# First layer's table of a four-layer graph network: relation products replaced by basis products and a constant coefficient matrix

### What is the reference?

```python
def _L0_gnn_ref(h, src, dst, rel_type, norm, bases, w_comp):   # 32 relations, 8 bases
    weight = jnp.einsum('rb,bio->rio', w_comp, bases)          # (32, 256, 256)
    xw = jnp.einsum('ni,rio->nro', h, weight)                  # the "table": (6250, 32, 256)
    msg = xw[src, rel_type] * norm
    out = jax.ops.segment_sum(msg, dst, num_segments=h.shape[0])
    return jax.nn.relu(out)

x = _layernorm(x + _L0_gnn_ref(x, src, dst, edge_type_32, edge_weight1, bases, w_comp), axis=-1)
# ... three more layers: 16 relations with gates, attention with 8 heads, 20 relations
```

### What does the change do?

Setup no longer makes the relation weights, and loads x, the bases and the coefficients early. One phase, layer0, replaces weights, splits and passes. For each of 49 windows it multiplies x with the 8 bases (4 banks of 6 matmuls), stores the result to `xb_dram`, loads it back so that the 128 partitions hold 16 nodes times 8 bases, and multiplies each such block with a constant block-diagonal matrix of coefficients (16 banks of 3 matmuls: high by high, high by low, low by high). ScalarE and VectorE take turns at emptying the 16 banks. The table's rows stand in another order, so `idx` is worked out by seven operations in setup. The removed functions are in the kernel above; the core of the rest:

```diff
-    table = nc.dram_tensor("table", (NWIN * P, R0 * D), F32).ap()
-    w0_dram = nc.dram_tensor("w0_dram", (R0, D, D), F32).ap()
+    table = nc.dram_tensor("table", (NW1 * P, R0 * D), F32).ap()
+    xb_dram = nc.dram_tensor("xb_dram", (NW1 * P, BASES * D), F32).ap()
...
+        raw_bases = W[:, 2 * 2 * BW:2 * 2 * BW + 2 * BW].rearrange("p (c n) -> p c n", c=2)
+        b_high = W_r[:, 0:2 * BW].rearrange("p (c n) -> p c n", c=2)
+        b_low = W_r[:, 2 * BW:4 * BW].rearrange("p (c n) -> p c n", c=2)
+        l_xb = W[:, 4 * BW:5 * BW]
+        l_table = A[:, 0:JS * D].rearrange("p (j c) -> p j c", c=D)
+        l_S = [A[:, JS * D:JS * D + BW], A[:, JS * D + BW:JS * D + 2 * BW], W[:, 5 * BW:6 * BW]]
+        l_S_low = [A_r[:, JS * D:JS * D + BW], A_r[:, JS * D + BW:JS * D + 2 * BW], W_r[:, 5 * BW:6 * BW]]
+        l_S_high = [ring_r[:, :, :].rearrange("p s c -> p (s c)")[:, u * BW:(u + 1) * BW] for u in range(2)]
+        comb_raw = targets1[:, 0:4 * P].rearrange("p (q c) -> p q c", q=4)
+        comb_high = work_r[:, 0:4 * P].rearrange("p (q c) -> p q c", q=4)
+        comb_low = work_r[:, 1536:1536 + 4 * P].rearrange("p (q c) -> p q c", q=4)
...
-        PHASES = ([("setup", None), ("weights", p0[0])] + relational(p0, walk0)[:-1] + [("fused", walk0), ("gat", walk1)] +
+        PHASES = ([("setup", None), ("layer0", None)] + [("fused", walk0), ("gat", walk1)] +
...
+        def table_place(i):
+
+            gp, quad = i // 4, i % 4
+            return l_table[:, gp * 8:(gp + 1) * 8, :].rearrange("p (g q) c -> p g q c", q=4)[:, :, quad, :]
+
+        def comb_bank(n):
+
+            return ps[:, 3 + n % 5, :]
...
-                load(dl_i, dst_last.partition_broadcast(NW1))
-                sp.wait_ge(u_wsel, 1)
-                for i4 in range(4):
-                    sp.dma_start(wsel[i4 * BASES:(i4 + 1) * BASES, i4 * R0:(i4 + 1) * R0], w_compT).then_inc(u_wrow, 16)
-                for half in range(2):
-                    if half:
-
-                        sp.wait_ge(u_wps, 16)
-                    for i4 in range(4):
-                        i0 = i4 * IB + half * HB
-                        sp.dma_start(basesS[i4 * BASES:(i4 + 1) * BASES],
-                                     bases[:, i0:i0 + HB, :].rearrange("b i o -> b (i o)")).then_inc(u_half, 16)
-                    for n in range(4):
-
-                        sp.wait_ge(u_wevac, 16 * half + 4 * n + 4)
-                        for i4 in range(4):
-                            i0 = i4 * IB + half * HB + n * 8
-                            sp.dma_start(w0_dram[:, i0:i0 + 8, :].rearrange("r i o -> r (i o)"),
-                                         wout[i4 * R0:(i4 + 1) * R0, n % 2, :]).then_inc(u_wst[n % 2], 16)
-                for s in range(2):
-                    sp.wait_ge(u_wst[s], 4 * 4 * 16)
+                sp.dma_start(dl_i, dst_last.partition_broadcast(NW1)).then_inc(u_last, 16)
+                load(X[:, 0:NW1, :], x[0:NW1 * P].rearrange("(w p) c -> p w c", p=P))
+                for c in range(2):
+                    load(raw_bases[:, c, :].rearrange("p (b o) -> p b o", o=D), bases[:, c * P:(c + 1) * P, :].rearrange("b p o -> p b o"))
+                sp.wait_ge(u_zero, 1)
+                for i in range(16):
+                    load(comb_raw[i * BASES:(i + 1) * BASES, i // 4, i % 4 * R0:(i % 4 + 1) * R0], w_compT)
...
-                load(X[:, :, :], x.rearrange("(w p) c -> p w c", p=P))
...
+            def layer0_transfers(_):
+                xb_rows = xb_dram.rearrange("(w p) c -> w p c", p=P)
+                rows = table.rearrange("(w p) c -> w p c", p=P)
+
+                def store_half(q, h):
+                    sp.wait_ge(l_act, TBANKS // 2 * q + TBANKS // 4 * (h + 1))
+                    sp.wait_ge(l_dve, TBANKS // 2 * q + TBANKS // 4 * (h + 1))
+                    sp.dma_start(rows[q, :, h * (JS // 2) * D:(h + 1) * (JS // 2) * D],
+                                 l_table[:, h * (JS // 2):(h + 1) * (JS // 2), :].rearrange("p j c -> p (j c)")).then_inc(l_t_free[h], 16)
+
+                for k in range(NW1 + 2):
+                    q = k - 2
+                    if k < NW1:
+                        sp.wait_ge(l_xb_free, XBANKS * (k + 1))
+                        sp.dma_start(xb_rows[k], l_xb).then_inc(l_xb_out, 16)
+                    if q >= 0:
+                        store_half(q, 0)
+                    if k < NW1:
+                        sp.wait_ge(l_xb_out, 16 * (k + 1))
+                        if k >= 3:
+                            sp.wait_ge(l_full, TBANKS * (k - 2))
+                        for g in range(BASES):
+                            sp.dma_start(l_S[k % 3][:, g * D:(g + 1) * D],
+                                         xb_dram[k * P + g * 16:k * P + (g + 1) * 16, :].rearrange("i (b o) -> (i b) o", o=D)).then_inc(l_s_in[k % 3], 16)
+                    if q >= 0:
+                        store_half(q, 1)
+                for h in range(2):
+                    sp.wait_ge(l_t_free[h], 16 * NW1)
...
+                ch(dve.tensor_copy(src_i, srcf[:, :]))
+                ch(dve.tensor_scalar(block_i, src_i, P - 1, None, ALU.bitwise_and))
+                ch(dve.tensor_scalar(src_i, src_i, QUADS - 1, None, ALU.bitwise_and))
+                ch(dve.tensor_scalar(in_four, src_i, float(JS * R0) - 1.0 / QUADS, None, ALU.mult))
+                ch(dve.scalar_tensor_tensor(in_block, block_i, 1.0 / QUADS - float(R0), in_four, ALU.mult, ALU.add))
+                ch(dve.scalar_tensor_tensor(in_block, types[:, walk0.tcol, :], float(JS), in_block, ALU.mult, ALU.add))
+                ch(dve.scalar_tensor_tensor(idx[:, 0:KP], srcf[:, :], float(R0), in_block, ALU.mult, ALU.add))
...
+                def turned_halves(k):
+                    turned = ps[:, 0, 0:D].rearrange("p (c n) -> p c n", c=2)
+                    if k >= 2:
+                        dve.wait_ge(l_xb_full, XBANKS * (k - 1))
+                    dve.wait_ge(l_turned, k + 1)
+                    dve.tensor_copy(xt_high[:, k % 2, :, :], turned).then_inc(l_xt_high, 1)
+                    dve.wait_ge(l_xt_high, k + 1)
+                    dve.tensor_tensor(xt_low[:, k % 2, :, :], turned, xt_high[:, k % 2, :, :].bitcast(F32), ALU.subtract).then_inc(l_xt_ready, 1)
+
+                def low_rows(m):
+                    dve.wait_ge(l_high, m + 1)
+                    dve.tensor_tensor(l_S_low[m % 3], l_S[m % 3], l_S_high[m % 2].bitcast(F32), ALU.subtract).then_inc(l_low, 1)
+
+                turned_halves(0)
+                for k in range(NW1 + 2):
+                    q, m = k - 2, k - 1
+                    for i in range(1, TBANKS, 2):
+                        if q >= 0:
+                            h, n = i // (TBANKS // 2), TBANKS * q + i
+                            if i % (TBANKS // 2) == 1 and q >= 1:
+                                dve.wait_ge(l_t_free[h], 16 * q)
+                            dve.wait_ge(l_full, n + 1)
+                            dve.tensor_copy(table_place(i), comb_bank(n).rearrange("p (g c) -> p g c", g=2)).then_inc(l_dve, 1)
+                        if i == 5 and k + 1 < NW1:
+                            turned_halves(k + 1)
+                        if i == 11 and 0 <= m < NW1:
+                            low_rows(m)
+                dve.wait_ge(l_low, NW1)
...
+                def evacuate_xb(k, b):
+                    if b == 0 and k >= 1:
+                        act.wait_ge(l_xb_out, 16 * k)
+                    act.wait_ge(l_xb_full, XBANKS * k + b + 1)
+                    act.activation(l_xb[:, b * 512:(b + 1) * 512], ps[:, 1 + b % 2, :], ACT.Copy).then_inc(l_xb_free, 1)
+
+                def high_rows(m):
+                    if m >= 2:
+                        act.wait_ge(l_full, TBANKS * (m - 1))
+                    act.wait_ge(l_s_in[m % 3], 16 * BASES * (m // 3 + 1))
+                    act.activation(l_S_high[m % 2], l_S[m % 3], ACT.Copy).then_inc(l_high, 1)
+
+                act.wait_ge(l_b_low, XBANKS)
+                for k in range(NW1 + 2):
+                    q, m = k - 2, k - 1
+                    for i in range(0, TBANKS, 2):
+                        if q >= 0:
+                            h, n = i // (TBANKS // 2), TBANKS * q + i
+                            if i % (TBANKS // 2) == 0 and q >= 1:
+                                act.wait_ge(l_t_free[h], 16 * q)
+                            act.wait_ge(l_full, n + 1)
+                            act.activation(table_place(i), comb_bank(n).rearrange("p (g c) -> p g c", g=2), ACT.Copy).then_inc(l_act, 1)
+                        if i in (2, 4, 6, 8) and k < NW1:
+                            evacuate_xb(k, i // 2 - 1)
+                        if i == 10 and 0 <= m < NW1:
+                            high_rows(m)
+                act.wait_ge(l_act, TBANKS // 2 * NW1)
...
-                pe.wait_ge(u_wrow, 64)
-                for m in range(32):
-                    if m % 16 == 0:
-                        pe.wait_ge(u_half, 64 * (m // 16 + 1))
```

(184 more changed lines are left out.)

16 lines of the change are left out of this document (1 added, 15 removed).

### What did one profiled run look like?

The page is one execution under the profiler, slowest core; times in us unless marked ns, Lnnn a source line. Parts: engine busy times, 40 slices in busy tenths (PEclk is TensorE's granted clock), DMA queues, the critical chain, the costliest instruction groups (busy, mean ns, idle before and its releaser), DMA issues.

```text
span 6961.5 us, 84351 instructions
## 1 busy us (share of the span) xinstructions
PE 5524.9 (79%) x20713; PEld 3917.6 (56%) x20714; DVE 3693.0 (53%) x9385; ACT 1706.2 (25%) x3309; POOL 3599.4 (52%) x3549
## 2 busy tenths in 40 slices
PE   4999999799999977777766666625999998776676
PEld 1887878677777733334334444413887787333333
DVE  2111111266666566666666666675666665655555
ACT  1444444344444400000022222213333332000000
POOL 0000000177777577777777777712333333777776
PEclk8999999899999977777788888857999999666666
DMA  5444444466666544444477777714666775444443
GB/s 153 193 188 184 187 167 188 174 202 220 216 214 219 204 124 124 123 124 123 123 226 243 242 243 244 245 44 157 236 236 236 234 241 205 116 116 116 116 116 112
DMA packets 440943, 1248.68 MB, mean 179 GB/s; under 512 B 133586, under 2 KB 214460, under 8 KB 401013
## 3 DMA queue, kind: packets, MB, share of 16 engines
q1 hardware_dynamic: 280165, 801.97, 32.5%
q0 software_dynamic: 160464, 443.17, 22.3%
HBM read 645.19 MB, written 599.62 MB: 179 GB/s over the span
## 4 chain that ended last, share of the span: by engine, by line
PE 54%; DVE 9%; issue 9%; POOL 6%; DMA 4%; SPq 2%; DVEq 1%; ACT 1%; POOLq 0%; ACTq 0%
PE ps L1405 24%; PE ps L1579 10%; PE ps L1429 7%; PE ps L1388 5%; PE ps L1562 5%; POOL A L661 3%; POOL ring L661 3%; DVE W L831 2%; DMA work<-place_dram 2%; DVE A L831 2%; SPq L508 1%; DVEq L797 1%; DMA A<-gat_table,ix 1%; PE ps L1478 1%; DVE S L984 1%
## 5 line engine op out<-in xcount | busy, mean ns | idle before, releaser
L649 POOL DMA_INDIRECT ring<-table,idx x2490 | 2367.0, 951 | 2170.8 <-DVEq L856 1308.7
L1405 PE MATMUL ps<-ring,W 128*128 128x256 f32 x3320 | 1197.3, 479 | 427.9 <-DVE W L831 262.9
L1405 PEld LDWEIGHTS ps<-ring,W 128*128 128x128 f32 x3320 | 684.8, 230 | 862.7 <-issue 407.3
L1388 PE MATMUL ps<-W_r,work_r 128*128 128x512 f32 x4800 | 1132.5, 395 | 2.1 <-DVE work_r L788 2.1
L831 DVE TENSOR_SCALAR W<-iota,dloc,norm 128x128 f32<-128x128 f32 x1660 | 602.7, 364 | 769.8 <-PE ps L1405 761.0
L1388 PEld LDWEIGHTS ps<-W_r,work_r 128*128 128x128 f32 x4800 | 896.1, 189 | 184.0 <-issue 3.3
L1405 PE MATMUL ps<-ring,A 128*128 128x256 f32 x1660 | 706.9, 535 | 281.6 <-DVE A L831 234.0
L674 POOL TENSOR_TENSOR ring<-ring,work 128x1024 f32<-128x1024 f32 x208 | 406.7, 1957 | 876.1 <-DMA ring<-rows_dram 876.0
L1579 PE MATMUL ps<-W_r,work_r 128*128 128x512 f32 x1960 | 701.5, 441 | 0.0
L849 DVE TENSOR_TENSOR X<-X,ps 128x256 f32 x1660 | 687.6, 414 | 14.2 <-PE ps L1405 11.4
L1405 PEld LDWEIGHTS ps<-ring,A 128*128 128x128 f32 x1660 | 338.2, 245 | 616.2 <-DVE A L831 396.4
(11 more groups left out here) (225 smaller groups left out, 6236.9 us busy)
## 6 DMA issues: line engine op xcount, KB each, us to landing
table<-A SPq DMA_DIRECT2D x200, 768.0 KB, 3.3
ring<-rows_dram SPq DMA_DIRECT2D x208, 528.0 KB, 4.7
table<-A SPq DMA_DIRECT2D x98, 1024.0 KB, 4.5
table<-A SPq DMA_DIRECT2D x49, 1280.0 KB, 5.5
table<-W SPq DMA_DIRECT2D x49, 1280.0 KB, 7.1
rows_dram<-ring SPq DMA_DIRECT2D x52, 1056.0 KB, 4.8
rows_dram<-A SPq DMA_DIRECT2D x52, 1056.0 KB, 4.7
table<-A SPq DMA_DIRECT2D x100, 512.0 KB, 2.6
```

The source lines that it names most:

```text
L649: pool.indirect_dma_start(out=f_ring[:, s % NR, :], out_offset=None, in_=src, in_offset=bass.IndirectOffsetOnAxis(ap=idx[:, s:s + 1], axis ...
L1388: ins = pe.matmul(ps[:, b, :], rows[:, u, c, :], w[:, c, b * 512:(b + 1) * 512], start=(n == 0), stop=(n == len(terms) - 1))
L1405: pe.matmul(ps[:, s % banks, 0:D], marks_[:, s % G, :], f_ring[:, s % NR, :], start=True, stop=True).then_inc(wk.step_done, 1)
```

### What were the times without the change?

| | us |
|---|---|
| median of 3 runs | 6961.56 (6959.62 to 6962.81) |
| the profiled execution, its time | 6963.31 |
| its span in the trace | 6961.5 |
| TensorE busy in the span | 5524.9 (79%) |
| VectorE busy | 3693.0 (53%) |
| GpSimd busy | 3599.4 (52%) |
| ScalarE busy | 1706.2 (25%) |
| mean granted TensorE clock, share of full | 0.858 |

### What happened to the run time?

Run time went down by 3.8%.

The changed kernel takes 6698.83 us (median of 8 runs, 6697.76 to 6704.28) against 6962.54 us before (8 runs, 6959.62 to 6965.62): 0.9623 of the time, 95% interval 0.9613 to 0.9634, 264 us less. The prediction was 6690 us, 6565 to 6800.

A forecast was written before the change was run, and what follows sets the result against it. The prediction took TensorE to bound the passes before, and transfers looping with copies to set 19.5 us a window after. It summed 6962 - 200 (layer) - 75 (setup) to about 6690 us, 6565 to 6800 in 8 of 10 cases.

The forecast's parts named there:

- TensorE bound the passes: Passes before the change: TensorE busy in all of 50 us, 227 instructions of 0.22 us, waiting 2.1 us in all.
- Transfers come close: New layer, each window: 4.2 MB of table and 1 MB of products stored, 14 us; 1 MB loaded, 3 to 4 us.
- a ring with ScalarE's copies: New layer: ScalarE waits for the previous window's second-half store before the next product store; queue empty about 2 us.
- 19.5 us a window: New layer: time taken for each window from the transfers and their loop with the copies.
- ScalarE's 2048-wide copy and VectorE's subtraction: New layer: with their engines' other copies, these keep ScalarE and VectorE below 10 us each a window.
- If the queue stays full: New layer, better case: 17 us a window, 6565 us for the kernel.
- 49 windows with filling and draining: Whole new layer: about 975 us against 1175 before, so 200 us saved.
- Setup gives 75: Setup: removing VectorE's wait behind the weights' matmuls and the late load of x gives about 82 us, less 7.
- the seven index operations: Setup: the added index work costs 7 us.
- Later phases keep their work: Phases after the first layer: work unchanged, so no saving counted there.
- The way to the other side: New layer: 1 KB-row loads and stores hinder each other, 26 us a window, 7005 us; slower given 0.04.

The follow-up runs named there:

- both rings cut: Changed kernel with the last basis bank emptied and the high and low parts made before the wait for the second half's store: 6599.72 us.

### Why was the prediction right, and which of its terms were off?

**Main cause.** The kernel became 264 us faster for two reasons that add up. The layer's table costs 187 us less, for the most part because a window of 128 nodes takes 72 large matmuls in place of 96: before, TensorE was busy in 687 of 700 us and a window cost about 22.5 us (102 instructions at 0.22 us); after, a window takes 19.56 us. TensorE no longer sets it; two rings of waits do, one through the stores and one through the high and low parts of the reloaded rows. With the 24 matmuls a window put back as idle work the kernel lost 119 us of these 187. The other 68 are, by an estimate from the same traces, 22 us for one window less, another 22 for two transposes in place of six in each of the others (22.04 us a window with the idle work, against 22.5), and the rest for one start in place of three passes with their splits and barriers. With the old setup put back under the new layer the kernel took 6775.1 us, 183 less than the 6958.3 of the kernel before on the same chip. Setup costs 77 us less: putting both of its parts back cost 76 us, of which the late load of x alone cost 21.

**TensorE bound the passes.** Right: 227 instructions in 50 us, with 2.1 us of waits in all passes. That it would cease to was right too: with 24 idle matmuls a window added, the kernel lost 119 us and not the 259 us that they take, as TensorE first had to use up its slack.

**Transfers come close, and a ring with ScalarE's copies keeps the queue empty for part of each window; 19.5 us a window.** The mechanism was right, and the ring is there: it lies on the chain of waits, and with the last basis bank emptied ahead of the wait for the store the kernel took 6632.8 us, 66 less. That the size came out as 19.56 was in part luck, as two terms were off in opposite ways. The transfers were put at 17 to 18 us a window and took 16.4 (84% of the window); the idle time was put at 2 us and was 3.1. What the prediction did not have is the second ring: it held ScalarE's 2048-wide copy and VectorE's subtraction to be harmless because each engine's sum stays below 10 us a window, which it does (8.1 and 8.3), but they stand in a row between TensorE's banks, 1.92 + 2.31 us in which TensorE can't begin the next window. Cutting the first ring alone brought the window from 19.56 to 18.23 us only, and cutting both to 17.65 us, 6599.7 us in all. Nor did it have the clock: in one window of three the granted clock fell to 0.50 after TensorE had waited 1.8 to 2.8 us, and six matmuls then took 2.93 us in place of 1.4; with the first ring cut the clock stayed at 1.00.

**If the queue stays full, 17 us a window, 6565 us.** Near: with both rings cut a window took 17.65 us, at 94% of the transfer engines and 97% of TensorE.

**49 windows with filling and draining, 975 us against 1175: 200 saved.** This is the term that was mis-sized. From 77.0 to 1078.4 us are 1001 us, since filling (31 us to the first combining matmul: splits, a basis product, 3.9 us for its store, the loads, the high and low parts) and draining (10 us) took 41 us and not some 20. Before, it was 1189 us from the load of the weights to the clearing, 14 more than forecast. Saved: 187.

**Setup gives 75.** Measured 76.6, and the cause was right: VectorE stood behind the weights' matmuls (56 us by the two traces, 55 by putting the work back, which began up to 9 us later there), and the load of x lay open (20 us by the traces, 21 by loading it late). But the sum came out by two errors that cancel: both together were put at 82 us and gave 77, and the seven index operations, put at 7, cost nothing that the total shows. They take 5.7 us of VectorE (70.2 to 75.9), beside the stores of the edge lists, the last of which lands at 76.9.

**Later phases keep their work.** Right: 5619.1 and 5619.3 us from the clearing to the end. That the two agree to 0.2 us is chance, as the same work took 5614 to 5618 us in the experiments' traces.

**The way to the other side, 1 KB loads and stores hindering each other at 26 us a window.** It did not come: loads and stores together moved 320 GB/s in the mean of the steady stretch and filled the transfer engines for 16 us a window. Loading by one transfer of 1 MB rather than eight of 128 KB changed little, 22 us the wrong way, for a reason that stays open.

### What carries over to other kernels?

Where a change takes work from the bounding engine, write down for each buffer who must wait for whom around one period, copies and the landing of stores included, and take the longest ring, not the largest sum of an engine: here no engine and no queue was full, and 19.56 us stood where the engines' sums said 16. A ring that pauses TensorE can cost twice, once for the wait and once for the clock after it. Then look for the next ring before pricing the removal of the first; and in a program-order engine, ask which unrelated work of the setup stands behind the part that goes away.

### What did the runs show of the hardware that was not expected?

- A store of 2 MB had moved all but its last packets 2.3 us before it landed: one of the 16 transfer engines was about 1 us later than the others. From the last packet's end to the landing were 0.4 to 0.5 us. A store of 2 MB with nothing beside it, the last of the layer, took 6.26 us from its issue.
- Over 16 us the mix of 2 MB stores, 1 MB stores and 1 KB-row loads ran at 391 GB/s, above the 374 that two sizes of store before had suggested.
- SyncE needed 5.9 us to issue eight loads of 128 KB while 2 MB stood ahead in its queue. Each landed 4.5 us after its own issue, the last about 10 us after the first issue; one load of 1 MB in their place landed 10.0 us after its issue too.
- After TensorE had waited 2.8 us for the low parts, the granted clock was 0.50 for the next dozen matmuls, 2.93 us for six in place of 1.4. Of the 36 windows of 200:900 12 had such a stretch; with the last basis bank emptied earlier none had.
